# State products of a chunked linear-attention loop issued at the head of the next iteration instead of in the second block of their own

### What does this kernel compute?

```python
x = hidden_states                                   # (4, 2048, 2048) f32
q, k, v = heads(x @ Wq, 64), heads(x @ Wk, 64), heads(x @ Wv, 128)   # 16 heads
s = clip(heads(x @ Ws, 64), -32, 32)
z = cumlogsumexp(s); g = exp(z[t-1] - z[t]); p = exp(s - z)
def step_k(hk, t):                                  # state 1: 64 x 64 per head
    hk = hk * g[t] + outer(k[t], p[t]); return hk, q[t] * 64**-0.5 @ hk
pv = softmax(scan(step_k))
def step_v(hv, t):                                  # state 2: 64 x 128 per head
    hv = hv * g[t] + outer(p[t], v[t]); return hv, pv[t] @ hv
o = scan(step_v)
o = o * rsqrt(mean(o**2) + 1e-5) * g_norm_weight
o = o * silu(x @ Wg)
x = layernorm(x + o @ Wo)
a = softmax(relu(x @ W1 + b1) @ W2 + b2)            # 8 experts of rank 64
x = layernorm(x + sum_k a[k] * (U[k] @ (V[k] @ x)))
```

### Which lines change?

The eight state products of an iteration (four `128*64` by 129 columns, four `128*64` by 64 columns) leave the second block and are issued at the head of the next iteration, in front of its scores, which are products of a 64-row shape. The code that reads the state moves with them: `state_out_v` now stands in front of the masks of the same iteration, and `state_out_s` behind them. At the last chunk of a group on odd cores `prefix_state` stays in the second block.

```diff
         wi = j - 2 if 0 <= j - 2 < NIT else None
         ai = j if j < NIT else None
+
         toks = []
+        a_st = None
+        if 0 < j <= NIT and c > 0:
+            a_st = state_update(j - 1)
         if ai is not None:
             toks.append(pe_scores(ai))
         if wi is not None:
@@ ...
         if ai is not None:
             pk = pe_prep(ai)
             act_ke(ai, pk)
+        if a_st:
+            st_s1[j] = state_out_v(j, False, a_st)
         if toks:
             dve_masks(wi, ai, toks)
+        if a_st:
+            state_out_s(j, a_st, st_s1[j])
         if j == NIT:
             dve_ot(j - 3)
         for post in pend_g:
@@ ...
         b_st = None
-        if j < NIT and c + 1 < NM:
-            b_st = state_update(j)
-        elif j < NIT and g + 1 < NG and NPF:
+        if j < NIT and c + 1 == NM and g + 1 < NG and NPF:
             b_st = prefix_state(g + 1)
         b_ct = pe_ct(j - 1) if 0 <= j - 1 < NIT else None
@@ ...
         if b_st:
-            st_s1[j + 1] = state_out_v(j + 1, c + 1 == NM, b_st)
+            st_s1[j + 1] = state_out_v(j + 1, True, b_st)
         if b_np:
             o3 = sm_max(j, b_np, r2)
```

### What does the profiler show before the change?

How to read it: one execution, slowest core, us unless ns; L and a number is a source line. 1 busy time by engine, 2 the same in 40 slices (tenths; PEclk the granted TensorE clock), 3 DMA queues, 4 the chain that set the end, 5 groups by cost and what they waited for, 6 DMA issues and landing times.

```text
span 878.6 us, 15119 instructions; the slowest of 8 cores (858.5 to 878.6 us)
## 1 busy us (share of the span) xinstructions
PE 842.3 (96%) x5521; PEld 454.6 (52%) x5585; DVE 363.4 (41%) x862; ACT 343.9 (39%) x747; POOL 149.1 (17%) x195
## 2 busy tenths in 40 slices
PE   3999999999999999999999999999999999999993
PEld 1444555555555555555555554444445666655551
DVE  1121254545555545464545555464553000022244
ACT  0211255654656455555555654101222222223334
POOL 6000012221222112122121222001112000001223
PEclk9999999999999999999999999999999999999997
DMA  8999802240522235222450117937903900006224
GB/s 149 172 169 171 147 1 49 50 94 3 97 49 49 45 54 97 49 43 38 114 97 1 36 69 166 285 118 112 176 0 60 215 15 1 1 1 144 97 97 195
DMA packets 13616, 77.45 MB, mean 88 GB/s; under 512 B 1632, under 2 KB 1632, under 8 KB 6624
## 3 DMA queue, kind: packets, MB, share of 16 engines
q0 software_dynamic: 9504, 57.51, 36.4%
q1 hardware_dynamic: 4032, 18.90, 5.5%
HBM read 124.47 MB, written 9.44 MB: 152 GB/s over the span
## 4 chain that ended last, share of the span: by engine, by line
PE 90%; DMA 5%; issue 2%; POOL 1%; DVE 1%; ACT 1%; POOLq 0%; DVEq 0%; ACTq 0%
PE p L247 64%; PE no L247 18%; DMA ws_a<-wsp 5%; PE tb L247 4%; PE aw L247 3%; PE st L247 1%; POOL xfm_a L301 1%; POOL ws_a L301 0%; ACT sqd_a L294 0%; DVE x_a L1172 0%; ACT mv_a L291 0%; POOLq L1388 0%; ACT x_a L291 0%; DVE bst_a L1008 0%; DVE x_a L267 0%
## 5 line engine op out<-in xcount | busy, mean ns | idle before, releaser
L247 PE MATMUL p<-s_a,xfm_a 128*128 128x512 bf16 x1117 | 253.0, 379 | 1.8
L247 PEld LDWEIGHTS p<-s_a,xfm_a 128*128 128x128 bf16 x1152 | 111.2, 98 | 123.9
L555 POOL TENSOR_TENSOR ng_a<-ng_a,gt_a 128x512 f32<-128x512 f32 x36 | 45.7, 1271 | 300.1 <-ACT gt_a L291 244.7
L247 PE MATMUL p<-x2fm_a,s_a 128*128 128x384 bf16 x512 | 87.5, 326 | 0.0
L267 DVE TENSOR_TENSOR awm_a<-aw,cbs 128x1024 bf16<-128x1024 f32 (+1 forms) x38 | 44.4, 1168 | 99.7 <-PE aw L247 99.7
L247 PE MATMUL p<-s_a,ofm_a 128*128 128x512 bf16 x325 | 74.6, 379 | 0.6
L247 PE MATMUL p<-xfm_a,wq_a 128*128 128x384 bf16 x384 | 66.2, 326 | 0.0
L247 PEld LDWEIGHTS p<-x2fm_a,s_a 128*128 128x128 bf16 x512 | 48.4, 97 | 32.1 <-issue 0.6
L247 PE MATMUL p<-xfm_a,wk_a 128*128 128x384 bf16 x384 | 64.4, 326 | 0.0
L247 PE MATMUL no<-s_a,ofm_a 128*128 128x512 bf16 x235 | 54.1, 379 | 0.3
L247 PEld LDWEIGHTS p<-s_a,ofm_a 128*128 128x128 bf16 x336 | 32.1, 98 | 36.1
(11 more groups left out here) (150 smaller groups left out, 1090.1 us busy)
## 6 DMA issues: line engine op xcount, KB each, us to landing
s_a<-w1p POOLq DMA_DIRECT2D x10, 1024.0 KB, 14.5
x_a<-x_main SPq DMA_DIRECT2D x9, 1024.0 KB, 13.0
s_a<-wvp POOLq DMA_DIRECT2D x8, 1024.0 KB, 18.6
s_a<-wgp POOLq DMA_DIRECT2D x8, 1024.0 KB, 12.0
s_a<-wop POOLq DMA_DIRECT2D x8, 1024.0 KB, 13.1
y<-x_a SPq DMA_DIRECT2D x16, 512.0 KB, 2.8
xfm_a<-xt_main POOLq DMA_DIRECT2D x12, 384.0 KB, 23.1
ws_a<-wsp POOLq DMA_DIRECT2D x8, 512.0 KB, 27.3
```

The lines of the kernel that those rows point to most:

```text
L247: return t.matmul(out, lhsT, rhs, start=start, stop=stop, is_transpose=tp, skip_group_check=skip)
L555: g_tok[it] = gop(lambda e: e.tensor_tensor(b, b, gt.ap(0, 512), ALU.mult), [sg, n])
```

### How fast was the old version?

| what | value |
|---|---|
| time, median of 3 runs | 878.39 us (877.83 to 879.69) |
| profiled execution, its own time | 880.18 us |
| span of the slowest core in it | 878.6 us |
| spans of even cores / odd cores | 876.9 to 878.6 / 858.5 to 860.8 us |
| mean granted TensorE clock, even / odd cores | 0.993 to 0.995 / 0.981 to 0.986 |
| TensorE products busy | 842.3 us, 96%, 5521 instructions |
| TensorE weight loads busy | 454.6 us, 52% |
| VectorE / ScalarE / GpSimd busy | 363.4 / 343.9 / 149.1 us |
| chain that ended last, by engine | PE 90%, DMA 5%, issue 2%, others 1% each or less |

### Faster or slower?

Change in run time: -0.37%.

The changed kernel took 875.7 us (median of 7 runs, 875.23 to 876.38) and the kernel before 879.13 us (7 runs, 877.83 to 879.69); the ratio is 0.9963 with a 95% interval of 0.9953 to 0.9973, so 3.4 us or 0.37% less. All medians of this document are over every execution, and all ratios leave out the slow ones: in a few executions of the kernel before and of two experiments the cores of a die ran at a lower granted clock and took longer. The profiled execution has a span of 873.7 us on its slowest core, 4.9 us less than before.

The account below looks back on a forecast made before the run. The prediction took TensorE as the bound, busy for 96% of the span. One change of tile shape saved, 0.09 us x 32 = 2.9 us, gave 875.5 us, with a range of 872.3 to 878.0.

Parts of the forecast that it names:

- TensorE's stream alone sets the loop's time: Attention loop: TensorE never runs dry, busy 96% of the span, so the length of its own stream counts.
- entering the state's shape: Second block, outputs before state products: last four take 0.31 us instead of 0.22, so entering 128x64 costs about 0.09 us.
- The second reading of a price: Head, projection to scores: 3.33 us less fifteen products at 0.2135 us (3.20) leaves about 0.13 us for entering 64x128.
- the state products cost about as much to leave: State products' total of 0.30 us exceeds what paired 64-column tiles need, so leaving their shape costs something similar to entering.
- passing directly from their shape to that of the scores: Head after the change, 128x64 to 64x128: counted as one change, so three replace four, saving 0.09 us x 32.
- The two outer cases of the prediction: Direct passage at the head: free saves 5.8 us; at 0.30 us it loses 3.8 us, about 882.2 us (slower: chance 0.08).
- the state's readers and the masks have room: Diagonals (two of 0.60 us), under 1 us VectorE, fit before numerators within 3.4 us; masks 0.7 us later, also covered.

### Why was the prediction right?

**The cause.** The kernel became 3.4 us faster (879.13 to 875.7 us) because the move leaves three changes of tile shape in an iteration on TensorE instead of four, and TensorE does not wait in that loop. The tile shape is the part of the array that a product occupies: 128x128 (full) for the projections, numerators, outputs and transposes, 128x64 for the products that update the state, 64x128 for the scores. With the same products in the same head, but four full-shape transposes between the 128x64 state products and the 64x128 scores, the fourth change is back, and so is the time: 879.56 us. With the eight state products split into two groups, which makes five changes, the kernel took 884.53 us. Loop time (from the first to the last iteration's numerators on the slowest core) follows the number of changes, and not where the state products stand, how long the products in front of them are, or where their readers stand:

| order of shapes in an iteration | changes | loop, us | time, us |
|---|---|---|---|
| before: full, 64x128, full, 128x64, full | 4 | 434.89 | 879.13 |
| only the readers of the state moved | 4 | 434.89 | 879.19 |
| state and scores at the head, transposes between | 4 | 434.89 | 879.56 |
| the change: full, 128x64, 64x128, full | 3 | 431.47 | 875.7 |
| scores first, then state: full, 64x128, 128x64, full | 3 | 431.47 | 876.6 |
| state in two groups: full, 128x64, 64x128, full, 128x64, full | 5 | 438.80 | 884.53 |

The step from four to three is worth 0.107 us an iteration; the two from three to five cost 0.115 us each, so the price is nearly but not exactly the same for each.

**What a change of shape is in the trace.** A weight load within one shape runs ahead, during the product before; behind a change it does not. Timeline after, weight loads and products of the first of each group:

```profile
387.69 0.14 PEld L247 LDWEIGHTS st<-vr_a,em_a 128*64 128x64 bf16 x4 [0.42 <-issue]
387.69 0.30 PE L247 MATMUL st<-vr_a,em_a 128*64 128x129 bf16 x4
...
387.98 0.11 PEld L247 LDWEIGHTS aw<-kq_a 64*128 64x128 bf16 x4
387.98 0.28 PE L247 MATMUL aw<-kq_a 64*128 64x128 bf16 x4
...
391.79 0.10 PEld L247 LDWEIGHTS no<-em_a,cbs 128*128 128x128 bf16 x1
392.00 0.27 PE L247 MATMUL no<-em_a,cbs 128*128 128x256 bf16 x1
```

Behind a projection of full shape the numerators' load starts 0.21 us ahead of their product; the state's and the scores' loads start with theirs, and the row for the state shows weight loading idle for 0.42 us before it, for no wait that the profile knows. A load takes 0.09 to 0.11 us, and that is about what a change costs. The Trainium skill, TensorEngine Tiling (Array Packing), section Key Properties, says that going to another tiling mode, unlike going to another tile of the same mode, drains TensorE. The trace fits that: behind a change no load runs ahead, and a change costs 0.107 us here, between two small shapes too (0.10 us). Whether the time is the drain or the load that could not be hidden, these runs do not separate.

**Point by point.** That TensorE's stream alone sets the loop's time was right: no wait of TensorE shows in the loop in either trace.

That entering the state's shape cost about 0.09 us was right: the outputs in front fell from 0.31 to 0.22 us.

The second reading of a price, 0.13 us for entering the scores' shape behind the projection, was wrong, but nothing was worked out from it. It took 0.2135 us for a 512-column product, a figure that no row shows. Sixteen of them took 3.45 us (406.93 to 410.38), 0.216 us each, so that fifteen are 3.24 of the 3.33 us and the passage costs 0.09 us, as the other one.

That the state products cost about as much to leave, and that passing directly from their shape to that of the scores costs one such price and not two or none, was an assumption when it was made. It held: the state products took 0.29 us with the scores behind them and 0.30 us with transposes behind them. The two outer cases of the prediction, 5.8 us gained if the direct passage were free and 3.8 us lost if it cost 0.30 us, are both excluded by the 0.10 us seen in the run with the split state.

The size was a little small: 0.09 x 32 = 2.9 us were forecast, 0.107 x 32 = 3.4 us measured. The mis-sized term is the price of one change, which was taken from the products in front of it alone. To the nanosecond the trace gives 0.094 us there (outputs with the state behind them 0.317 us, without 0.223, medians). Another 0.010 us stood behind the return to the full shape: the transposes of the coefficients took 0.122 us behind the state and take 0.112 us behind the outputs. The rest, 0.003 us, is spread over the head.

That the forecast time, 875.5 us, lies 0.2 us from the measured 875.7 is luck in part. It started from 878.39 us, the median of three executions; over seven the kernel before took 879.13 us, and the same 2.9 us taken from that give 876.2 us.

That the state's readers and the masks have room was right. The GpSimd diagonals ended at 389.69 us (start at 388.51, 1.18 us for both) and the product that needs them started at 392.11, 2.4 us of room. The masks started 1.18 us after the head's first product, against 0.51 before, 0.67 us later where 0.7 was forecast, and ended at 390.10 us, 2.2 us ahead of the product that reads them (392.33). With only the readers moved the kernel took 879.19 us, so they neither gained nor cost.

What the prediction did not look at is the work behind the masks on VectorE. The gated output has to end before the next output products overwrite the tile it reads; its room shrank from 1.10 to 0.72 us with the change. That was enough in the loop. With the scores first and the state behind them it was 0.39 us, with the state split in two 0.16 us, and in those two kernels TensorE waited for it once behind the loop, 0.27 and 0.41 us.

### What carries over to other kernels?

When TensorE is the bound, count the changes of tile shape in its stream and put groups of the smaller shapes next to each other, whichever of them comes first: here the change saved cost 0.107 us on top of the columns, 0.37% of the time for one change in each of 32 iterations. To find it, compare the distance between starts for the same group with different successors, and check in the weight-load rows whether the next load ran ahead. Then check that whatever reads the moved products still has room in front of its own reader, and so has the work that stands behind those readers on their engine: here the gated output kept 0.72 of 1.10 us.

### What did the runs show of the hardware?

- A change of shape cost about the same for all pairs seen in the timelines: projection (full) to scores or to state 0.09 us, transposes (full) to state (128x64) 0.21 - 0.12 = 0.09 us, transposes to scores (64x128) the same, state to scores 0.23 - 0.13 = 0.10 us. I had expected that a passage between the two small shapes might be free or dearer.
- The chain that ended last went from 90% TensorE to 83% TensorE and 6% VectorE, although TensorE's waits in the loop stayed at none. Such a share tells that another path comes close in places (0.72 us of room instead of 1.10), not that something waits.
- Two profiled executions differed by 1.6 us ahead of any changed instruction; distances between marks within the loop repeated to 0.01 us on the four even cores of an execution and in kernels with the same number of changes, far closer than whole times do.
